# Score products in two 64-row tiles of TensorE, and group weights stacked twice

## The diff under test

The scores and transposed scores are cut at row 64 of the contraction: rows 0 to 63 are multiplied into one bank while the rest are multiplied into the other, then the two swap banks and accumulate. A semaphore stands between the two halves, and the first half of the other product is issued in between. S does this from its 14th tile on. For the group weights, 20 rows in place of 32 are stacked (60 rows), once from partition 0 and once from partition 64, and each copy makes one bank; the moving operand keeps only the 512 columns of its own bank. The first head keeps its 96 rows, in two halves with the wait between them.

```diff
 def stack_g(hd):
+    first = HEAD_DIM * (hd % HG)
+    for r, (a, b) in enumerate(((g_hi, g_hi), (g_hi, g_lo), (g_lo, g_hi))):
+        for c in range(NC):
+            rows = slice(HALF * c + GP_NUM * r, HALF * c + GP_NUM * (r + 1))
+            sp.dma_start(ga_st[rows, hd % G_SLOTS, :].bitcast(F32),
+                         a[first:first + GP_NUM, :].bitcast(F32)).then_inc(signal, 16)
+            sp.dma_start(gb_st[rows, gb_slot(hd), :].bitcast(F32),
+                         b[first:first + GP_NUM, c * CH:(c + 1) * CH].bitcast(F32)).then_inc(signal, 16)
...
-    jobs.append((TT * hd + TT + LAG + AV_LAG + 0.7, load_attn, hd))
+    jobs.append((TT * hd + TT + LAG + AV_LAG + (3.3 if hd < HEADS - 1 else 0.7), load_attn, hd))
...
+def half(bank, weights, moving, rows, first):
+    a, b = (0, 1) if first else (1, 0)
+    pe.matmul(ps[:, bank + a, :], weights[0:HALF, :], moving[0:HALF, a * CH:(a + 1) * CH],
+              start=first, stop=not first)
+    return pe.matmul(ps[:, bank + b, :], weights[HALF:rows, :], moving[HALF:rows, b * CH:(b + 1) * CH],
+                     start=first, stop=not first)
...
 def scores(s, rest=False):
+    if rest:
+        pe.wait_ge(s_half, s - LAG + 1)
+        half(s_bank(s), weights, moving, SPLIT, False).then_inc(s_mm, 1)
+        return
...
+    if by_halves(s):
+        half(s_bank(s), weights, moving, SPLIT, True).then_inc(s_half, 1)
+        return
...
 def transposed(j, rest=False):
+    if rest:
+        pe.wait_ge(st_half, j + 1)
+        half(st_bank(j), weights, moving, AUG, False).then_inc(st_mm, 1)
+        return
...
-    for c in range(NC):
-        mm = pe.matmul(ps[:, st_bank(j) + c, :], k_st[:, h, m * P:(m + 1) * P], q_st[:, h, c * CH:(c + 1) * CH],
-                       start=True, stop=True)
-    mm.then_inc(st_mm, 1)
+    half(st_bank(j), weights, moving, AUG, True).then_inc(st_half, 1)
...
 def group_weights(j):
     for c in range(NC):
-        mm = pe.matmul(ps[:, gg_bank(j) + c, :], ga_st[:, slot, m * P:(m + 1) * P],
-                       gb_st[:, slot, c * CH:(c + 1) * CH], start=True, stop=True)
+        rows = slice(HALF * c, HALF * c + G_ROWS)
+        mm = pe.matmul(ps[:, gg_bank(j) + c, :], weights[rows, :], gb_st[rows, gb_slot(hd), :], start=True, stop=True)
     mm.then_inc(gg_mm, 1)
...
 # order of a step: gg, first half of S and of ST (in either order), then
+if scores_first(s):
+    for tile in s_at(s):
+        scores(tile, rest=True)
+if 0 <= j + 1 < TILES:
+    transposed(j + 1, rest=True)
+if not scores_first(s):
+    for tile in s_at(s):
+        if by_halves(tile):
+            scores(tile, rest=True)
```

More of the change, by code:

```diff
@@ L28 @@
 SPLIT = 3 * HEAD_DIM
+HALF = P // 2
+G_ROWS = 3 * GP_NUM
 AUG = SPLIT + 2
@@ L38 @@
 AV_RUN = 2
-RING, COPIES, VALUES, G_SLOTS = 6, 3, 4, 2
+RING, COPIES, VALUES, G_SLOTS, GB_SLOTS = 6, 3, 4, 2, 3
 AV_PARTS = P // HEAD_DIM
@@ L159, in gg_bank, with gb_slot, g_landed, by_halves @@
     return GG_BANK if j <= DRAIN else (GG_BANK, S_BANK, ST_BANK)[(j - DRAIN) % 3]
+def gb_slot(hd):
+    return (hd + 1) % GB_SLOTS if hd > 0 else 0
+def g_landed(hd):
+    return 16 * (12 * (hd // G_SLOTS + 1) - (6 if hd % G_SLOTS == 0 else 0))
+def by_halves(s):
+    return s >= LAG
 def side_turn(what, g, part):
@@ L250, in metaformer_layer @@
         k_st = sb("k_st", [AUG, HG, TOK], F32R)
-        ga_st = sb("ga_st", [SPLIT, G_SLOTS, TOK], F32R)
-        gb_st = sb("gb_st", [SPLIT, G_SLOTS, TOK], F32R)
+        ga_st = sb("ga_st", [P, G_SLOTS, TOK], F32R)
+        gb_st = sb("gb_st", [P, GB_SLOTS, CH], F32R)
         gw = sb("gw", [P, NT, HEAD_DIM])
@@ L320, in metaformer_layer @@
         lse_in = [sem(f"lse_in{h}") for h in range(HG)]
+        s_half, st_half, g_half = sem("s_half"), sem("st_half"), sem("g_half")
         st_mm, st_exp, gg_mm, a_ok = sem("st_mm"), sem("st_exp"), sem("gg_mm"), sem("a_ok")
@@ L403, in stack_g @@
                     sp.wait_ge(gg_mm, TT * (hd - G_SLOTS + 1))
-                stack((g_hi, g_hi, g_lo), ga_st, rows_of(hd), hd % G_SLOTS, g_stacked[hd % G_SLOTS])
-                stack((g_hi, g_lo, g_hi), gb_st, rows_of(hd), hd % G_SLOTS, g_stacked[hd % G_SLOTS])
+                signal = g_stacked[hd % G_SLOTS]
+                if hd == 0:
+                    stack((g_hi, g_hi, g_lo), ga_st, rows_of(hd), hd % G_SLOTS, signal)
+                    for r, part in enumerate((g_hi, g_lo, g_hi)):
+                        sp.dma_start(gb_st[HEAD_DIM * r:HEAD_DIM * (r + 1), 0:NC, :].bitcast(F32),
+                                     part[rows_of(hd), :].bitcast(F32).rearrange("p (c n) -> p c n", n=CH)).then_inc(signal, 16)
+                    return
[7 more added lines that the diff above has]
+                                     b[first:first + GP_NUM, c * CH:(c + 1) * CH].bitcast(F32)).then_inc(signal, 16)
             def load_lse(hd):
@@ L539, in split_piece @@
                     if what == "g":
-                        for slot in range(G_SLOTS):
-                            pool.wait_ge(g_stacked[slot], 6 * 16 * (HG // G_SLOTS) * g)
+                        for hd in range(HG * g - G_SLOTS, HG * g):
+                            pool.wait_ge(g_stacked[hd % G_SLOTS], g_landed(hd))
                     else:
@@ L969, in side, with scores @@
                     mm.then_inc(side_mm, 1)
-            def scores(s):
+            def half(bank, weights, moving, rows, first):
[4 more added lines that the diff above has]
+                                 start=first, stop=not first)
+            def scores(s, rest=False):
                 hd, t = divmod(s, TT)
                 g, h = divmod(hd, HG)
+                weights, moving = q_st[:, h, t * P:(t + 1) * P], k_st[:, h, :]
+                if rest:
+                    pe.wait_ge(s_half, s - LAG + 1)
+                    half(s_bank(s), weights, moving, SPLIT, False).then_inc(s_mm, 1)
+                    return
                 if s == 0:
@@ L982, in scores, with transposed @@
                     pe.wait_ge(s_max, s - 2)
+                if by_halves(s):
+                    half(s_bank(s), weights, moving, SPLIT, True).then_inc(s_half, 1)
+                    return
                 for c in range(NC):
-                    mm = pe.matmul(ps[:, s_bank(s) + c, :], q_st[0:SPLIT, h, t * P:(t + 1) * P],
-                                   k_st[0:SPLIT, h, c * CH:(c + 1) * CH], start=True, stop=True)
+                    mm = pe.matmul(ps[:, s_bank(s) + c, :], weights[0:SPLIT, :], moving[0:SPLIT, c * CH:(c + 1) * CH],
+                                   start=True, stop=True)
                 mm.then_inc(s_mm, 1)
-            def transposed(j):
+            def transposed(j, rest=False):
                 hd, m = divmod(j, TT)
                 g, h = divmod(hd, HG)
+                weights, moving = k_st[:, h, m * P:(m + 1) * P], q_st[:, h, :]
+                if rest:
+                    pe.wait_ge(st_half, j + 1)
+                    half(st_bank(j), weights, moving, AUG, False).then_inc(st_mm, 1)
+                    return
                 if j == 0:
@@ L1010, in group_weights @@
                 if m == 0:
-                    pe.wait_ge(g_stacked[slot], 6 * 16 * (hd // G_SLOTS + 1))
+                    pe.wait_ge(g_stacked[slot], g_landed(hd))
                 if j == 0:
@@ L1020, in group_weights @@
                     pe.wait_ge(st_exp, j)
+                weights = ga_st[:, slot, m * P:(m + 1) * P]
+                if hd == 0:
+                    moving = gb_st[:, 0:NC, :].rearrange("p c n -> p (c n)")
+                    half(gg_bank(j), weights, moving, SPLIT, True).then_inc(g_half, 1)
+                    pe.wait_ge(g_half, j + 1)
+                    half(gg_bank(j), weights, moving, SPLIT, False).then_inc(gg_mm, 1)
+                    return
                 for c in range(NC):
-                    mm = pe.matmul(ps[:, gg_bank(j) + c, :], ga_st[:, slot, m * P:(m + 1) * P],
-                                   gb_st[:, slot, c * CH:(c + 1) * CH], start=True, stop=True)
+                    rows = slice(HALF * c, HALF * c + G_ROWS)
+                    mm = pe.matmul(ps[:, gg_bank(j) + c, :], weights[rows, :], gb_st[rows, gb_slot(hd), :], start=True, stop=True)
                 mm.then_inc(gg_mm, 1)
```

## The computation

```python
attn = softmax(einsum('bhnd,bhmd->bhnm', q, k) * scale, axis=-1)
gw = softmax(einsum('bhnd,hmd->bhnm', q, gp) / t, axis=-1)      # 20 group entries per head
group_weight = einsum('bhnm,bhkm->bhnk', gw, gw)
attn = attn * group_weight
attn = attn / (attn.sum(axis=2, keepdims=True) + 1e-08)
out = einsum('bhnm,bhmd->bhnd', attn, v)
x = x + out.transpose(0, 2, 1, 3).reshape(b, h, w, 384) @ W_proj
...                                                             # then the MLP on x
```

## Where the time went without the edit

| What | Value |
|---|---|
| Median time of three runs | 331.96 us |
| Time of the profiled execution | 332.34 us |
| Its span on the slowest core | 330.5 us |
| TensorE matmul busy | 312.7 us (95%), 2035 matmuls |
| TensorE weight load busy | 205.9 us (62%), 2035 loads |
| VectorE busy | 273.5 us (83%) |
| ScalarE busy | 254.9 us (77%) |
| GpSimd busy | 170.2 us (51%) |
| Matmul lines gg / S / ST / values | 71.3 / 65.2 / 63.2 / 51.8 us |
| Granted clock of the 8 cores | 0.995 to 1.0 |

### Profiler output for the unedited kernel

The page is one execution under the profiler, slowest core; times in us unless marked ns, Lnnn a source line. Parts: engine busy times, 40 slices in busy tenths (PEclk is TensorE's granted clock), DMA queues, the critical chain, the costliest instruction groups (busy, mean ns, idle before and its releaser), DMA issues.

```text
span 330.5 us, 6241 instructions; the slowest of 8 cores (326.6 to 330.5 us)
## 1 busy us (share of the span) xinstructions
PE 312.7 (95%) x2035; PEld 205.9 (62%) x2035; DVE 273.5 (83%) x521; ACT 254.9 (77%) x395; POOL 170.2 (51%) x384
## 2 busy tenths in 40 slices
PE   7999869989999999999999989999999999999895
PEld 6887856566756667575756655766566564554572
DVE  3649958988999999889889889899998996656953
ACT  1246887778889988888988879899999896652682
POOL 4665645455563765348566446745533545551400
PEclk9999998999999999999999999999999999999999
DMA  7765894051037341710600824048031040000013
GB/s 192 226 169 136 207 213 101 0 117 46 3 80 174 74 97 45 169 40 1 146 15 1 192 65 100 16 108 185 12 74 41 3 105 11 16 0 14 1 50 143
DMA packets 14434, 27.99 MB, mean 85 GB/s; under 512 B 4418, under 2 KB 9186, under 8 KB 14402
## 3 DMA queue, kind: packets, MB, share of 16 engines
q1 hardware_dynamic: 13346, 26.16, 32.2%
q10 hardware_dynamic: 1056, 1.43, 1.6%
HBM read 5.44 MB, written 1.57 MB: 21 GB/s over the span
## 4 chain that ended last, share of the span: by engine, by line
PE 68%; DVE 14%; issue 7%; ACT 5%; DMA 3%; SPq 2%; POOL 1%; DVEq 0%; ACTq 0%; POOLq 0%
PE ps L1022 12%; PE ps L1003 11%; PE ps L1052 11%; PE ps L984 11%; DVE neg_s L1298 7%; PE ps L928 5%; DVE attn L1312 4%; PE ps L936 3%; PE ps L871 3%; PE ps L1120 2%; PE ps L1132 2%; DMA y<-x 2%; PE ps L963 1%; ACT neg_s L795 1%; PE ps L1090 1%
## 5 line engine op out<-in xcount | busy, mean ns | idle before, releaser
L1312 DVE CUSTOM_DVE_ANT_0 attn<-ps,attn 128x1024 f32<-128x1024 f32 x96 | 117.1, 1220 | 27.5 <-PE ps L1022 25.5
L795 ACT ACTIVATE neg_s<-neg_s,neg_max 128x1024 f32<-128x1024 f32 x96 | 110.5, 1151 | 26.5 <-DVE neg_s L1298 24.2
L1298 DVE TENSOR_SCALAR_CACHE_REDUCE neg_s<-ps 128x1024 f32<-128x1024 f32 x96 | 116.2, 1215 | 3.2 <-PE ps L984 3.2
L784 ACT ACTIVATE attn<-ps 128x1024 f32<-128x1024 f32 x96 | 97.5, 1016 | 10.3 <-PE ps L1003 9.8
L632 POOL TENSOR_TENSOR crec<-csum,minus_one 128x1 f32<-128x1 f32 x95 | 52.1, 548 | 74.5 <-DVE csum L1312 74.4
L1022 PE MATMUL ps<-gb_st,ga_st 96*128 96x512 f32 x192 | 71.3, 452 | 0.6 <-DVE csum L1312 0.5
L984 PE MATMUL ps<-k_st,q_st 96*128 96x512 f32 x192 | 65.2, 423 | 4.2 <-DVE neg_s L1298 3.9
L1003 PE MATMUL ps<-q_st,k_st 98*128 98x512 f32 x192 | 63.2, 410 | 4.5 <-DMA q_st<-lse_lo 2.6
L1052 PE MATMUL ps<-attn,vc 128*32 128x256 f32 x768 | 51.8, 385 | 0.2 <-POOL vc L641 0.2
L984 PEld LDWEIGHTS ps<-k_st,q_st 96*128 96x128 f32 x192 | 31.6, 189 | 24.9 <-DVE neg_s L1298 20.9
L1003 PEld LDWEIGHTS ps<-q_st,k_st 98*128 98x128 f32 x192 | 34.0, 190 | 20.7 <-ACT attn L784 8.7
(11 more groups left out here) (127 smaller groups left out, 332.5 us busy)
## 6 DMA issues: line engine op xcount, KB each, us to landing
ga_st<-g_hi SPq DMA_DIRECT2D x24, 128.0 KB, 2.3
gb_st<-g_hi SPq DMA_DIRECT2D x24, 128.0 KB, 2.3
k_st<-k_hi SPq DMA_DIRECT2D x23, 128.0 KB, 2.3
q_st<-q_hi SPq DMA_DIRECT2D x22, 128.0 KB, 2.3
k_st<-k_lo SPq DMA_DIRECT2D x12, 128.0 KB, 2.3
ga_st<-g_lo SPq DMA_DIRECT2D x12, 128.0 KB, 2.4
gb_st<-g_lo SPq DMA_DIRECT2D x12, 128.0 KB, 2.3
attn_t<-o_s SPq DMA_DIRECT2D x47, 32.0 KB, 1.9
```

Source lines behind the costliest of these rows:

```text
L784: act.activation(attn[:, j % RING, :], wide(st_bank(j)), ACT.Exp).then_inc(st_exp, 1)
L795: act.activation(neg_s[:, s % COPIES, :], neg_s[:, s % COPIES, :], ACT.Exp, bias=neg_max[:, s:s + 1], scale=-1.0, accum_out=row_sum[:, s:s ...
L1298: dve.tensor_scalar(neg_s[:, s % COPIES, :], wide(s_bank(s)), -1.0, 3.4e38, ALU.mult, ALU.min, accum_out=neg_max[:, s:s + 1]).then_inc(s_m ...
L1312: dve.tensor_tensor_reduce(a, wide(gg_bank(j)), a, 1.0, 1e-8, ALU.mult, ALU.add, csum[:, j:j + 1]).then_inc(a_ok, 1)
```

## On the chip

New time over old: 1.695, so slower.

The changed kernel takes 560.23 us (median of four runs, 559.15 to 566.84) against 331.75 us; the ratio is 1.695 (95% interval 1.685 to 1.705). The ratio counts only those runs in which no half of the chip was slower than the other, so it is not quite that of the two medians. The forecast of 324.5 us was wrong in direction and size.

What follows compares the result with a forecast made beforehand. TensorE was taken to set the pace, with VectorE's 27.5 us of idle time as nearly the most to regain; 18 us saved less 10 us added leaves about 8 us, so 324.5 us, range 314 to 342 us.

Steps and rivals of the forecast that it cites:

- TensorE sets the pace, and VectorE idles for it: Attention steps: TensorE takes 5.53 us per two steps, VectorE needs about 4.88 and idles 27.5 us ahead of its multiply.
- without a gap: TensorE's stream before the change: products follow one another with no idle time, two steps taking 5.53 us.
- The group weights as one pair save 0.2 us a step: Group weights: one pair replaces two matmuls, 0.2 us less a step, some 18 us over 88 of 96 tiles.
- A product by halves costs four matmuls in two pairs, as long as before: Scores and transposed scores: if 64-row tiles run side by side, halving costs no added time; a 512-column matmul costs about 0.23 us.
- The other side: 64- and 32-row parts drain TensorE or await doubled loads: 15 to 20 us lost, about 348 us; slower by over 1%: 0.28.
- Changes of shape around the side work, and the first head: Side-work block ends: 0.1 to 0.15 us per new change, about 8 us over some 50 blocks; first head 2 us.

## Looking back

### Why the prediction was wrong

The main cause is that the scores' two parts have 64 and 32 rows and so never ran side by side. TensorE took 32 rows from partition 64 as a tile of another shape: at each change between the two, four times a step, the next matmul started 0.32 to 0.44 us after the one ahead, where 0.23 us is usual, and the granted clock fell on top of that, to 0.707 to 0.819 over the span. Two rows of zeros more, 34 in place of 32, with nothing else taken away, brought 560.2 down to 380.2 us; the same for the first head's group weights brought it to 366.8 us. Two 64-column matmuls a step, on 2 rows and so again in another shape, put back into the kernel with 34 rows for the scores, cost 88 us.

Point by point:

- **TensorE sets the pace, and VectorE idles for it: right for the changed kernel, only in part for the one before.** In the changed kernel VectorE's passes last the same 1.22 us and its idle time ahead of the multiply grew from 27.5 to 135.5 us. But before, TensorE's products do not follow "without a gap": in the very stretch that the prediction read, the scores' weight load waited for VectorE's maximum of the tile ahead:

```profile
162.45 0.30 PEld L984 LDWEIGHTS ps<-k_st,q_st 96*128 96x128 f32 x2 [0.42 <-DVE neg_s L1298]
```

- **The group weights as one pair save 0.2 us a step: right.** From the group weights to the next product it was 0.68 us in the mean before (100 to 250 us) and 0.50 us with 34 rows for the scores (110 to 250 us). Where nothing is waited for it is 0.34 us; in about two of five steps it is some 0.6 us, for the scores still wait for VectorE there.
- **"A product by halves costs four matmuls in two pairs, as long as before": the step that failed.** It holds for the transposed scores (64 and 34 rows, both parts starting at 234.14 us). For the scores (64 and 32 rows) the second part started 0.32 to 0.44 us after the first, and the next product 0.42 to 0.43 us after that. At the full clock a tile took 3.75 us in place of 2.68 us: 1.07 us more, about 103 us over 96 tiles.
- **The other side was named, but priced more than ten times too low.** The prediction did name a drain between parts of 64 and 32 rows as the strongest way to a slower kernel, but at 0.23 us a step "and more", 15 to 20 us in all; the loss was 228 us. Four matmuls in a row at 0.23 us would take 0.92 us a step in place of 0.46. The scores' two halves took 1.50 us (234.37 to 235.12 and 235.45 to 236.20 us), so the changes of shape cost more than the lost overlap. A step took 1.07 us more, before the clock.
- **The clock was not in the sum at all.** Before, all cores held 0.995 to 1.0; after, 0.707 to 0.819. At half the clock a tile took 6.1 us. Taking the 103 us off the 228, some 125 us are left for the clock (an estimate; no run held the clock up with the 32-row tiles in place). The slowest core gives much the same: at a mean of 0.707 it spent 331 of its 565 us at half the clock, and 331 x (1 - 3.75 / 6.1) is 128 us. In the same execution the core with clock 0.819 took 501.9 us, on the same instructions.
- **Later copies of the attention: put at nothing.** The change also moved the copies of the attention of all heads but the last (the `load_attn` line of the diff) 2.6 steps later, behind those of the log-sums, and a projection needs them. Before, it did not wait for them; after, it waited 3.1 us for them on all eight cores, and 4.2 us in both kernels with 34 rows for the scores. In the changed kernel the clock fell at that wait, or just behind it, on every core and stayed at half for 89 to 133 us; with 34 rows it came back after 3 to 10 us. By the rates of 3.75 and 6.1 us a tile, 89 to 133 us at half the clock cost 34 to 51 us, a part of the 125 (an estimate; no run moved the copies back).
- **Changes of shape around the side work, and the first head: too low.** The prediction put 0.1 to 0.15 us on each change and 8 us in all, but some 50 blocks with two ends each make 10 to 15 us at that price. The six side matmuls held TensorE for 1.49 us until the group weights (205.17 to 206.66 us, with 34 rows for the scores) against 1.11 us before (163.48 to 164.59 us), so 0.38 us for the two ends of a block. The first head's group weights, put at 2 us, cost 13 us: so much came back with their two rows of zeros.

So even without 32-row tiles nothing is gained. On core 0 of either kernel, from 100 to 250 us, a tile took 2.84 us in place of 2.66 (64.67 us of multiplies of 1.222 us against 68.71 us of 1.220), some 17 us over 96 tiles. The group weights' gain goes into the changes of shape around the side work and the values, into halves that wait for their own first half (in most steps one of the two second halves starts 0.33 in place of 0.23 us after the product ahead of it), and into waits for VectorE. Of the last 34 us of the loss, the projection's wait is another 4.2 us, and the low clock most of the rest: the slowest core, at 0.939, took 12 us longer than core 0 at 0.979. These parts were read from rows, not separated by a run.

The Trainium skill, TensorEngine Tiling (Array Packing), section Key Properties, says that changing the tiling mode drains TensorE, while different tiles can load weights and multiply in parallel. The traces agree on both: 0.00 us between the starts of 64 and 34 rows, 0.32 to 0.44 us between those of 64 and 32.

### What to carry to other kernels

Before cutting a contraction into row tiles, look at how many rows each part has, not only where it starts: 64 with 34 rows overlapped here, 64 with 32 did not, and two rows of zeros were worth 180 us. Count changes of shape per step as you would count waits, at 0.1 to 0.2 us each at the full clock (1.11 us for four short matmuls of another shape, with two changes each; 0.38 us for the two ends of a block of side work), with the side work and the untouched products among them. Then ask whether TensorE, emptied that often, keeps its clock: here, by the estimate above, that cost about as much as the drains, and a busy share of 97% did not show it. And look at what a moved copy feeds: a wait of 3 us, made by the change itself, was followed by 89 us and more at half the clock.

### What the runs showed of the hardware

The low clock began at a wait that the kernel before has too, and how long it stayed went with the changes of shape. TensorE by stretches of 2 us (busy us and count, granted clock, DMA), first before, then after:

```profile
46.00:48.00 2.00, 0.35 (x2) 1.00 0.94 227
48.00:50.00 2.00, 2.00 (x8) 0.65 0.79 180
50.00:52.00 2.00, 2.00 (x6) 0.50 0.06 10
52.00:54.00 2.00, 1.43 (x5) 1.00 0.84 195
```

```profile
46.00:48.00 2.00, 0.61 (x3) 0.85 0.76 179
50.00:52.00 2.00, 2.00 (x6) 0.50 0.09 15
...
62.00:64.00 2.00, 2.00 (x4) 0.50 0.00 0
```

Both fall to 0.50, which is 1.2 GHz, after TensorE stood nearly idle for the DMA of the log-sums. Before, two of the eight cores fall, and the full 2.4 GHz are back at 52 us. After, it stays at 0.50, but for 3.4 us, through nearly the whole first head, to 122 us, in which the group weights alternate 64 and 32 rows as well, although the rows call TensorE busy without a gap: matmuls that follow each other only after a drain count as busy here. With 34 rows for the scores the clock is back between 82 and 106 us on the eight cores; with the first head's group weights at 34 rows too, between 52 and 80 us on the seven cores that lost it (core 1 loses it once more, for 3.5 us). The 32-row tiles thus lengthen the low clock most, but not alone: with the scores in one piece of 96 rows among 64-row tiles it stayed low as well, from 303 to 378 us on its slowest core. In the later heads of the changed kernel the clock goes back and forth between the two levels (1.00 from 220 to 280 us, 0.50 from 280 to 360 us), and the falls at 174 and 280 us on this core follow no wait of TensorE over 1.5 us. The Trainium skill, TensorE: Matmul & The Clock Gate, section What's actually happening, says that the throttled clock, 1.2 GHz, is the default and that activity releases it to 2.4 GHz. The two levels agree with these rows; that an engine shown as busy can stay at the lower one is what these rows add.
